# Moving four VectorE operations of a decoder's cross-attention and expert stages to ScalarE and GpSimd

## What was changed

The second norm's application (from block 2 on) goes from VectorE to GpSimd. The gated product zg and the last addition fin go from VectorE to GpSimd, and since they read PSUM there is now a ScalarE copy ahead of each, zs and fs. The down product waits for the copy fs in place of fin. GpSimd's list in a stage is put in another order; TensorE turns zg after the second transposition of a stage rather than before the second score tile; VectorE makes zgT_lo after the second maximum rather than first in the stage, and ScalarE's copy_zT comes later in its list.

```diff
@@ TensorE
         def query(b):
-            pe.wait_ge(h2_ok, b + 1)
+            if b < 2:
+                pe.wait_ge(h2_ok, b + 1)
+            else:
+                pe.wait_ge(h2_later, b - 1)
...
         def down(b):
             if b:
-                pe.wait_ge(fin_ok, b)
+                pe.wait_ge(fs_ok, b)
...
                 query(s + 1)
-            if leaves:
-                turn(fb)
             if attends:
                 xscores(s, 1)
             if mixes:
                 xtranspose(NT * s - 1)
+            if leaves:
+                turn(fb)
             if attends:
                 vtranspose(s)
@@ ScalarE
+        def copy_z(b):
+            act.wait_ge(z_ps, b + 1)
+            if b:
+                act.wait_ge(zg_ok, b)
+            act.activation(zs[:, :], b_z[:, :], ACT.Copy).then_inc(zs_ok, 1)
+
+        def copy_f(b):
+            act.wait_ge(f_ps, b + 1)
+            if b:
+                act.wait_ge(fin_ok, b)
+            act.activation(fs[:, :], b_z[:, :], ACT.Copy).then_inc(fs_ok, 1)
...
                 copy_query(s + 1)
-            if leaves:
-                copy_zT(fb)
             if routes:
                 rsqrt3(fa)
...
                 copy_xt(s - 1, 3)
+            if leaves:
+                copy_zT(fb)
             if attends:
                 copy_vT(s)
                 xexp(NT * s + 1)
+            if leaves:
+                copy_f(fb)
             if routes:
                 copy_h3T(fa)
...
                 xexp(NT * s + 3)
+            if routes:
+                copy_z(fa)
             if attends:
                 copy_xt(s, 1)
@@ VectorE
-        def gated(b):
...
-        def finish(b):
...
         for s in range(B + 3):
...
-            if leaves:
-                lo_zT(fb)
             if attends:
                 xmax(NT * s)
             if routes:
                 normalise3(fa)
             if attends:
                 xmax(NT * s + 1)
+            if leaves:
+                lo_zT(fb)
+            if attends:
                 xsum(NT * s)
...
-            if leaves:
-                finish(fb)
...
-            if s + 2 < B:
-                normalise2(s + 2)
-            if routes:
-                gated(fa)
             if mixes:
                 second_residual(s - 1)
                 stats3(s - 1)
@@ GpSimd
+        def normalise2(b):
+            pool.wait_ge(rs2_ok, b // HALF + 1)
+            pool.wait_ge(qx_ps, b - 1)
+            pool.tensor_scalar(h2[:, b % 2, :], xs[:, b, :], mv2[:, b, 0:1], rs2[:, b:b + 1], ALU.subtract,
+                               ALU.mult).then_inc(h2_later, 1)
...
+        def gated(b):
+            pool.wait_ge(zs_ok, b + 1)
+            pool.wait_ge(gate_steps, 4 * b + 4)
+            if b:
+                pool.wait_ge(zT_ps, b)
+            pool.tensor_tensor(zg[:, :].rearrange("p (e r) -> p e r", r=RANK),
+                               zs[:, :].rearrange("p (e r) -> p e r", r=RANK),
+                               spread(gt[:, :], RANK), ALU.mult).then_inc(zg_ok, 1)
+
+        def finish(b):
+            pool.wait_ge(fs_ok, b + 1)
+            if b >= 2:
+                pool.wait_ge(stored[b % 2], 16 * (b // 2))
+            pool.tensor_tensor(fin[:, b % 2, :], fs[:, :], xs[:, b, :], ALU.add).then_inc(fin_ok, 1)
...
-        for s in range(B + 2):
-            for i in range(NT):
-                t = NT * s + i
-                if i == 0 and s < B:
-                    own_values(s)
-                if s < B:
...
-                if i == 0 and s + 1 < B:
-                    own_keys(s + 1)
-                if i == 1 and s >= 2:
-                    lo_h3T(s - 2)
-                if s == 1:
-                    split_up(i)
+        for s in range(B + 3):
+            fa, fb = s - 2, s - 3
+            attends, routes, leaves = s < B, 0 <= fa < B, 0 <= fb
+            if attends:
+                own_values(s)
+            if s + 2 < B:
+                normalise2(s + 2)
+            if s + 1 < B:
+                own_keys(s + 1)
+            if attends:
+                xnorm(NT * s)
+            if leaves:
+                finish(fb)
+            if routes:
+                lo_h3T(fa)
+            if s == 1:
+                split_up(0)
+                split_up(1)
+            if attends:
+                xnorm(NT * s + 1)
+                xnorm(NT * s + 2)
+            if s == 1:
+                split_up(2)
+            if attends:
+                xnorm(NT * s + 3)
+            if routes:
+                gated(fa)
+            if s == 1:
+                split_up(3)
```

More of the change, by code:

```diff
@@ L257, in program @@
     zg = at("zg", [P, HID], WOH + 14 * KB)
+    zs = at("zs", [P, HID], WOH + 16 * KB)
+    fs = at("fs", [P, HID], WOH + 18 * KB)
     h3T_hi, h3T_lo, zgT_hi, zgT_lo = (at(n, [P, C, P], 96 * KB + 2 * KB * i, F32R)
@@ L375, in program @@
     h2_ok = sem("h2_ok")
+    h2_later = sem("h2_later")
     qx_ps = sem("qx_ps")
@@ L407, in program @@
     z_ps = sem("z_ps")
+    zs_ok = sem("zs_ok")
+    fs_ok = sem("fs_ok")
     zg_ok = sem("zg_ok")
@@ L1343, in normalise2 @@
                 dve.wait_ge(q_ps, N)
-            if b >= 2:
-                dve.wait_ge(qx_ps, b - 1)
             dve.tensor_scalar(h2[:, b % 2, :], xs[:, b, :], mv2[:, b, 0:1], rs2[:, b:b + 1], ALU.subtract,
@@ L1496, in choose_gate @@
             dve.wait_ge(es_ok, b + 1)
+            if b:
+                dve.wait_ge(zg_ok, b)
             dve.tensor_tensor(gt[:, :], esc[:, :], sc2[:, :], ALU.mult).then_inc(gate_steps, 1)
@@ L1687, in _ @@
         pool.wait_ge(kvx_ok, 2)
-        own_keys(0)
-        for s in range(B + 2):
-            for i in range(NT):
-                t = NT * s + i
-                if i == 0 and s < B:
-                    own_values(s)
-                if s < B:
-                    pool.wait_ge(xrz_ok, t + 1)
-                    pool.tensor_tensor(ex[:, t % 3, :, :], ex[:, t % 3, :, :], spread(xrz[:, t % 2, :], XK),
-                                       ALU.mult).then_inc(xn_ok, 1)
-                if i == 0 and s + 1 < B:
-                    own_keys(s + 1)
-                if i == 1 and s >= 2:
-                    lo_h3T(s - 2)
-                if s == 1:
-                    split_up(i)
+        def normalise2(b):
[3 more added lines that the diff above has]
+                               ALU.mult).then_inc(h2_later, 1)
@@ new lines, in xnorm @@
+        def xnorm(t):
+            pool.wait_ge(xrz_ok, t + 1)
+            pool.tensor_tensor(ex[:, t % 3, :, :], ex[:, t % 3, :, :], spread(xrz[:, t % 2, :], XK),
+                               ALU.mult).then_inc(xn_ok, 1)
+        def gated(b):
+            pool.wait_ge(zs_ok, b + 1)
+            pool.wait_ge(gate_steps, 4 * b + 4)
+            if b:
+                pool.wait_ge(zT_ps, b)
+            pool.tensor_tensor(zg[:, :].rearrange("p (e r) -> p e r", r=RANK),
+                               zs[:, :].rearrange("p (e r) -> p e r", r=RANK),
+                               spread(gt[:, :], RANK), ALU.mult).then_inc(zg_ok, 1)
```

## What the kernel has to compute

```
x = x + attention(layernorm(x))            # 32 heads: linear attention and sliding window
x = x + cross_attention(layernorm(x), ctx) # 16 heads, 32 projected keys
h = layernorm(x)
scores = (h Wr^T) keys^T                   # 64 experts
gate = softmax over the 16 best scores, else 0
z = h A^T                                  # 64 experts x rank 8 = 512
x = x + 2 * ((z * gate per expert) B^T)
```

## Baseline

| what | us |
|---|---|
| median of 3 runs (lowest to highest) | 903.91 (900.99 to 904.95) |
| the profiled execution's own time | 902.41 |
| its span in the trace | 900.2 |
| busy over the span: TensorE, VectorE, ScalarE, GpSimd | 843.4, 670.5, 500.2, 543.0 |

### Its profile

How to read it: one execution, slowest core, us unless ns; L and a number is a source line. 1 busy time by engine, 2 the same in 40 slices (tenths; PEclk the granted TensorE clock), 3 DMA queues, 4 the chain that set the end, 5 groups by cost and what they waited for, 6 DMA issues and landing times.

```text
span 900.2 us, 15351 instructions
## 1 busy us (share of the span) xinstructions
PE 843.4 (94%) x4956; PEld 690.0 (77%) x4956; DVE 670.5 (74%) x1328; ACT 500.2 (56%) x1324; POOL 543.0 (60%) x544
## 2 busy tenths in 40 slices
PE   4799999999999999999999999999999967889986
PEld 3688888888888888888888888888888743555554
DVE  7646877678777868686878677767788769888963
ACT  2645566666565656575656656665656425444431
POOL 0456776767675767585867667676776617343320
PEclk9899999999999999999999999999999999999999
DMA  8501011001100110101010111100000000000000
GB/s 252 146 24 47 14 48 47 25 24 36 37 24 24 36 40 21 48 25 36 12 48 24 36 30 43 36 24 25 24 28 21 0 1 1 1 25 12 13 24 23
DMA packets 26782, 31.67 MB, mean 35 GB/s; under 512 B 2624, under 2 KB 15168, under 8 KB 26704
## 3 DMA queue, kind: packets, MB, share of 16 engines
q1 hardware_dynamic: 26704, 30.70, 11.3%
HBM read 28.59 MB, written 2.10 MB: 34 GB/s over the span
## 4 chain that ended last, share of the span: by engine, by line
PE 81%; DVE 9%; issue 4%; POOL 3%; ACT 2%; DMA 0%; SPq 0%; POOLq 0%; DVEq 0%; ACTq 0%
PE bank L546 6%; PE bank L544 6%; PE bank L545 6%; PE bank L611 6%; PE bank L612 6%; PE bank L601 6%; PE bank L586 6%; PE bank L574 6%; PE bank L505 4%; PE bank L507 3%; PE bank L506 3%; PE bank L555 3%; PE bank L563 3%; PE bank L595 3%; PE bank L533 2%
## 5 line engine op out<-in xcount | busy, mean ns | idle before, releaser
L1582 POOL TENSOR_TENSOR qr<-qs,cst 128x512 f32<-128x512 f32 x64 | 83.1, 1298 | 152.8 <-ACT qs L945 152.8
L544 PE MATMUL bank<-wq_hi,hT_hi 128*128 128x512 f32 x256 | 110.5, 431 | 0.0
L953 ACT ACTIVATE eq<-qs,qmx 128x128 f32<-128x128 f32 x256 | 99.7, 399 | 14.0 <-DVE qmx L1259 14.0
L945 ACT ACTIVATE qs<-bank 128x512 f32<-128x512 f32 x64 | 38.2, 598 | 123.1 <-PE bank L546 123.1
L611 PE MATMUL bank<-wo_hi,oF 128*128 128x512 f32 x256 | 104.6, 409 | 1.3 <-ACT oF L978 1.3
L546 PE MATMUL bank<-wq_hi,hT_lo 128*128 128x512 f32 x256 | 101.8, 398 | 0.0
L1259 DVE TENSOR_REDUCE qmx<-qs 128x4 f32<-128x512 f32 x64 | 43.8, 685 | 77.8 <-ACT qs L945 77.7
L612 PE MATMUL bank<-wo_lo,oF 128*128 128x512 f32 x256 | 101.5, 397 | 0.0
L545 PE MATMUL bank<-wq_lo,hT_hi 128*128 128x512 f32 x256 | 100.9, 394 | 0.0
L505 PE MATMUL bank<-wkv_hi,hT_hi 128*128 128x256 f32 x256 | 87.4, 341 | 7.3 <-DVE wkv_lo L1217 2.8
L1575 POOL TENSOR_TENSOR qswap<-qs,cst 128x256 f32<-128x256 f32 x128 | 91.7, 739 | 0.0
(11 more groups left out here) (187 smaller groups left out, 2361.0 us busy)
## 6 DMA issues: line engine op xcount, KB each, us to landing
raw<-in_Wq SPq DMA_DIRECT2D x32, 256.0 KB, 2.8
raw<-in_Wo SPq DMA_DIRECT2D x32, 256.0 KB, 2.6
xs<-in_x SPq DMA_DIRECT2D x8, 256.0 KB, 4.5
raw<-in_Wk SPq DMA_DIRECT2D x16, 128.0 KB, 2.3
raw<-in_Wv SPq DMA_DIRECT2D x16, 128.0 KB, 2.8
ctx_sb<-in_ctxT SPq DMA_DIRECT2D x4, 512.0 KB, 7.0
out_x<-fin SPq DMA_DIRECT2D x8, 256.0 KB, 2.0
raw<-in_AT SPq DMA_DIRECT2D x4, 256.0 KB, 2.6
```

The lines of the kernel that those rows point to most:

```text
L544: pe.matmul(Qp[:, :], hi[c], wq_hi[k % 2][:, c, :], start=(c == 0), stop=False)
L953: op = act.activation(eq[:, g, :], qs[:, g, :], ACT.Exp, bias=qmx[:, g:g + 1], accum_out=qsm[:, g:g + 1])
```

## A guess before measuring

TensorE, in order and busy 16.0 of 17.5 us per full stage, was to wait for a later zgT_lo: +5 us in full stages, +4.5 in the tail, -2.5 early, sum +7, giving 911 us, range 902 to 918.

## Timing with the edit

The kernel now needs 2.4% more time.

The changed kernel took 925.07 us (median of 4 runs, 923.52 to 925.99) against 903.86 us (4 runs, 900.99 to 904.95) before: a ratio of 1.0238, 95% interval 1.0210 to 1.0265, about 21 us slower. The profiled execution has a span of 921.7 us against 900.2.

The account below looks back on a forecast made before the run.

Parts of the forecast that it names:

- zgT_lo's delay: In a full stage, zgT_lo behind both score maxima and the third norm starts the up product at about 6.6 us, 2.3 later.
- The saved wait: In each full stage, GpSimd makes h3T's low part earlier, so TensorE's 1.30 us wait before the down product should vanish.
- About 1.0 us per stage, five stages, +5: Five full stages (attention, routing, up product all present): later up product, net of the saved wait, costs +5 us.
- The tail, "+4.5": Last three stages: zg's ScalarE copy and GpSimd multiplication cost about +1.1 us each, the final addition likewise; +4.5 together.
- The early stages, "-2.5": First three stages gain from the second norm leaving VectorE and own_keys moving ahead: -2.5 us, less than 1 each.
- The named way to "not slower": Relieved VectorE reaches zgT_lo in time, full stages fall to 16.1 us, total near 899; faster 0.12, same 0.22.

## Review

### Why the prediction failed in size

The forecast was +7 us, to 911, in a range of 902 to 918; measured were +21.2 us, 925.07. The direction was right, and so was the wait that was to cause it. Two terms of the sum were too small, the full stages and the tail, mainly because the sum had no term for TensorE's clock behind that wait.

**The main cause** is the new list order of the expert chain. TensorE turns zg, ScalarE copies it as zgT_hi, VectorE makes the remainder zgT_lo, and the up product needs both. VectorE now makes zgT_lo only behind both first score maxima and the third norm, so TensorE, which works through its list in order, waits ahead of the up product: 19.7 us in all against 4.8 before. And behind that wait the product ran mostly at half clock in three of the five full stages (granted clock 0.61 to 0.63 on the average), so that it took 4.45 us instead of 2.87. With the three list positions put back alone, all moved operations left in place, the kernel took 910.38 us (ratio 1.0089 instead of 1.0238). With the three positions changed alone in the old kernel it took 928.33 us (ratio 1.0290). The two parts do not add up: the order alone costs more than the whole change, and what is left without it, some 8 us, goes with the moved operations and GpSimd's new order, which no run separates.

**zgT_lo's delay: the right chain, somewhat too short.** The step said that the third norm waits for ScalarE's rsqrt behind the query's copy, and put the up product at 6.6 us into a stage, 2.3 later than before. Measured in stages 3 to 7: 7.89, 6.57, 7.02, 6.68 and 6.29 us, which is 3.5, 2.3, 2.7, 2.4 and 3.0 later, 13.8 us in all instead of 11.5. Stage 4 is the forecast's case. In stage 5 the norm itself took 1.00 us instead of 0.55. In stage 7 no query is copied, and the product before began 3.30 us into the stage, so that there was more to lose. Where zgT_lo alone was moved ahead of the third norm, the kernel took 913.52 us; where the turn and the copy stood early and zgT_lo alone stayed late, 935.10 us.

**The saved wait: right, but not everywhere.** The wait for the low part of h3T, ahead of the down product, fell from 7.6 to 1.2 us in total. Stage 7 had only 0.29 us of it to give, where the sum took 1.30. With smaller savings beside it the full stages gave back 7.2 us; the sum had 6.5.

**"About 1.0 us per stage, five stages, +5": the step that failed.** It measured +11.3 us (1.9, 2.2, 2.6, 0.7 and 3.9). The sum priced the product behind the wait as long as the one before, at full clock. In stages 4, 5 and 7 it lost 1.6 us each, 4.7 in all; the other 2.3 us of later starts are the step above. With ten matmuls on constants put into the wait of each full stage and nothing else changed, all five products took 2.8 to 2.9 us at a granted clock of 1.00, zgT_lo came no earlier, and the kernel took 914.77 us (ratio 1.0140). The page before already showed a granted clock of 0.88 to 0.93 in the tail, where TensorE waits; the prediction listed waits and left out what follows them. The Trainium skill, page "TensorE: Matmul & The Clock Gate", section "Part 1: The HAM clock gate (the "warmup" mystery)", says that the array runs at 1.2 GHz until recent activity releases it to 2.4. The trace agrees in part: behind such a wait most matmuls were 0.43 us apart, against 0.23 at full clock; but two of the five waits left the clock at 1.00, and in stage 5 it fell only after the product's first matmuls.

**The tail, "+4.5": too small for the same reason.** Stage 8 and the rest cost 9.4 us. The price of one moved operation was about right: the last zg comes 1.06 us later than before (a wait of 1.84 us against 0.78), and the last addition ends 1.97 us behind the product against 0.71, so +1.26. But the first of the three tail stages waited 0.6 us less for zg and the second 1.0 more, so that zg cost 1.4 us there and not 3.3. TensorE's three waits for zgT_lo grew by 1.0 us in all. The largest part of the loss is the clock: the last up product ran mostly at half clock (granted clock 0.53; 4.86 us from its first to its last matmul against 2.63 before), about 2.2 us, and the up product ahead of it lost another 1.5. These parts make some 7.4 us; the other 2 are not assigned. The clock falls there with either part of the change. The old kernel with the new order alone has 29.4 us behind the start of stage 8's output projection, against 23.3; and with the moved operations alone, the three positions put back, it is 28.7, with the last up product again at a granted clock of 0.54.

**The early stages, "-2.5": about right in the sum.** Stage 2 gained 1.9 us and stage 1 0.2; "less than 1 us each" in three stages did not come. With the new order alone, the second norm still on VectorE and GpSimd's list as it was, stage 2 gained nothing (18.37 us against 18.39); with the gated product and the last addition put back on VectorE in the changed kernel it kept its gain (16.47). So the gain belongs to the second norm's move and GpSimd's order.

**The named way to "not slower": did not come.** VectorE did get 11.6 us less work, but its list order, not its load, set the time of zgT_lo. With the gated product and the last addition back on VectorE, the order kept, the kernel took 928.66 us, no faster.

Open is why two of five waits left the clock up: behind 3.33 and 2.51 us the product ran at 1.00, behind 2.41, 2.86 and 2.99 it did not. In the three other kernels that kept zgT_lo behind the third norm, without filler (the order alone; the two operations back on VectorE; turn and copy early), all fifteen products of the full stages ran at 0.50 to 0.66, behind waits of 2.75 to 5.01 us. With zgT_lo ahead of the norm, one wait of 1.97 us was followed by 0.68, and two of 1.97, one of 2.46 and one of 2.56 by 1.00. The price in any one stage is therefore not forecast by the wait's length. About 2.9 us of the difference between the two profiled executions lie ahead of the stages, where the change does not act.

### What to carry to other kernels

When work leaves a busy engine, look at the order of what stays: an operation that a waiting TensorE needs belongs ahead of whatever in its engine's list waits for a longer chain. A new TensorE wait of two or three microseconds should be priced twice, for itself and for the work behind it at half the clock; here the second price, 1.6 us for a product, came in three of five full stages, so it is a bound and not a sum. The quick sign of it was TensorE's busy time, 8.6 us more at an unchanged count of matmuls.

### What the runs showed of the hardware

- Ten matmuls on data nobody needs, put into TensorE's wait in each of five stages, made the changed kernel about 9 us faster (ratio to the kernel before 1.0140 instead of 1.0238). In the full stages some 4.7 us of it are three products that then ran at a granted clock of 1.00 instead of 0.61 to 0.63.
- The second norm's application (two per-partition scalars, 128x512) takes GpSimd 2.07 us or more, a product or sum of two such tiles 1.05 to 1.27 us on the average. On VectorE the same operation had a mean of 0.63 us. It is off the path here: TensorE never waits for it.

```profile
819.54 2.07 POOL L1695 TENSOR_SCALAR h<-xs,mv,rs 128x512 f32<-128x512 f32 x1
```

- The third norm on VectorE (128x512, two per-partition scalars) took 0.55 us in 35 of the 40 full stages of the eight profiled kernels. The other five, and only they, ran beside GpSimd's product for kbd (the next block's keys), and took 1.00 to 1.37 us. Why is not shown.
